# Gated linear attention block: the order of a small copy, two groups of DMA requests and some VectorE work around the chunk boundary

### What is the reference?

```python
def block(x, Wq, Wk, Wv, Wo, Wa, ba, CB, SCB, bias):     # x: 4 x 2048 x 512, 16 heads of 64
    h = layernorm(x)
    q, k, v = elu(h @ Wq) + 1, elu(h @ Wk) + 1, h @ Wv    # 512 -> 1024 each
    a = sigmoid(h @ Wa + ba + 2.0)                        # one decay per token and head
    # scan over the tokens, per head:
    #   S = a*S + k v^T;  z = a*z + k;  out = (q S) / (q z + eps)
    x = x + out @ Wo
    return x + (layernorm(x) @ CB.T) * (SCB / 127) + bias
```

### Which lines change?

ScalarE copies pc behind the relu and exp of q unit 1 (and in the opening behind the v copy of half 1 of the second step). SP asks for the product rows of each half as soon as that half's inputs are free: half 1 before the decays are stored in the step with b = 1, half 0 directly behind the decay rows. On VectorE the gate's decays go ahead of the scaled q, x_lo(0) goes ahead of the masking of half 0, the statistics and moments move around the q products, and the scan of D half 0 goes behind the second q product. In the opening the second pair's x rows are loaded earlier, two weight splits move, and TensorE does the k and v units of half 1 ahead of the first state update. The state updates stay eight operations of 65 columns.

```diff
             for n, u in enumerate(order):        # SP, opening
                 for kt in range(KT):
                     sp.dma_start(raw[KT * n + kt], slab(u)[:, kt, :]).then_inc(raw_loaded[n], 16)
+                if n == 2:
+                    sp.wait_ge(stats_ready, 1)
+                    for s in range(2):
+                        sp.wait_ge(xnT_ready[s], 1)
+                        sp.dma_start(xt[s][:, :], x_rows[C * (2 + s):C * (2 + s) + C, :]).then_inc(x_loaded[s], 16)
...
-                def spread_products(r, n):
+                def products(r, n):
+                    wait(sp, qs_ready[r], one[0 - r])
+                    wait(sp, pc_ready, one[0])
...
-                if b == 1 and exists(i + 3):
+                if b == 1 and exists(i + 3) and exists(i):
                     load_rows()
                 if exists(i - 2):
                     store_rows(1, i - 2, one[-2])
+                if b == 1 and exists(i):
+                    products(1, this)
                 if gates:
                     store_decays()
                     if not exists(i):
                         sp.wait_ge(w_lo_ready, KT)
                     spread_decays(0, coming)
+                    products(0, coming)
                     if exists(i + 3):
                         load_columns()
                 if b == 0 and exists(i + 2):
-                    if second:
-                        store_norm()
                     spread_norm()
-                if exists(i - 1):
-                    sp.wait_ge(qs_ready[1], one[-1])
-                if exists(i):
-                    sp.wait_ge(qs_ready[0], one[0])
-                    sp.wait_ge(pc_ready, one[0])
-                    spread_products(1, this)
-                if exists(i + 1):
-                    spread_products(0, coming)
+                if b == 0 and exists(i):
+                    products(1, this)
+                if b == 0 and exists(i + 1):
+                    products(0, coming)
...
-                if second:                        # ScalarE
-                    split_hi(4)
                 if gates and not first:
                     exp_logits()
+                if second:
+                    split_hi(5)
                 if exists(i):
                     k1_parts()
-                    if second:
-                        split_hi(5)
                     copy_v(1)
+                if second:
+                    chunk_decay(-1, None, 32, None)
...
                     q_parts(0)
-                    if not first:
-                        chunk_decay()
                     q_parts(1)
                     if first:
                         split_hi(3)
-                        chunk_decay()
+                        split_hi(4)
+                    else:
+                        chunk_decay(i, one, c32[1], c32[0])
                     copy_v(0)
...
-                for r in (1, 0):                  # VectorE
-                    if exists(i - r):
-                        masked(r)
+                if exists(i - 1):
+                    masked(1)
+                if gates and not first:
+                    x_lo(0, pairs[1], xT_in[:, :, tokens(0)])
+                if exists(i):
+                    masked(0)
+                if second:
+                    split_lo(5)
+                    elu_k(1, 0)
                 if gates and not first:
                     logit_sums()
                 if exists(i):
                     state(0)
+                if gates and not first:
+                    decays()
                 for r in (1, 0):
                     if exists(i - r):
                         scaled_q(r)
-                if gates and not first:
-                    x_lo(0, pairs[1], xT_in[:, :, tokens(0)])
-                    decays()
-                if second:
-                    x_stats(x16[1])
-                    dve.wait_ge(stats_ready, pairs[1])
-                    x_moments(pairs[1])
-                    split_lo(4)
...
-                    elu_q(0, 0)
-                    decay_matrix(0)
                     if normal:
                         x_stats(x16[2])
                         dve.wait_ge(stats_ready, pairs[2])
                         dve.wait_ge(norm_stored, x16[0])
+                    elu_q(0, 0)
+                    if normal:
+                        x_moments(pairs[2])
                     elu_q(1, 1)
                     if first:
                         split_lo(3)
-                    if normal:
+                        x_stats(x16[2])
+                        dve.wait_ge(stats_ready, pairs[2])
                         x_moments(pairs[2])
+                        split_lo(4)
+                    decay_matrix(0)
...
+                opening = isinstance(i, int) and i == 0     # TensorE
+                if opening:
+                    k1_unit()
+                    v1_unit()
                 if exists(i):
                     delta(0)
...
-                if exists(i):
+                if exists(i) and not opening:
                     k1_unit()
                     v1_unit()
```

More of the change, by code:

```diff
@@ L463, in load_rows @@
                         sp.wait_ge(stats_ready, pairs[1])
-                        if not exists(i):
-                            sp.wait_ge(xnT_ready[s], 1)
                         sp.dma_start(xt[s][:, :], x_rows[bass.ds(later, C), :]).then_inc(x_loaded[s], 16)
@@ L491, in step @@
                 gates = b == 1 and exists(i + 1)
-                second = isinstance(i, int) and i == 0
                 if isinstance(i, int) and i == NC - 3:
                     output_weights()
-                if b == 0 and exists(i + 2) and not second:
+                if b == 0 and exists(i + 2):
                     store_norm()
@@ L731, in copy_v, with chunk_decay @@
                         .then_inc(v_ready[r], 1)
[L733 to L737, removed]
-                    if exists(i):
-                        act.wait_ge(pbc_loaded[1], c32[0])
-                        wait(act, state_ready[1], one[-1])
+                def chunk_decay(n, counted, products0, products1):
+                    held = slice(0 if exists(n + 1) else GH, PT if exists(n) else GH)
+                    if exists(n + 1):
+                        act.wait_ge(pbc_loaded[0], products0)
+                        if exists(n):
+                            act.wait_ge(state_ready[0], counted[0])
+                    if exists(n):
+                        act.wait_ge(pbc_loaded[1], products1)
+                        wait(act, state_ready[1], counted[-1])
                     act.activation(pc[:, held, :], pbc[:, held, L - 1:C:L], ACT.Copy).then_inc(pc_ready, 1)
@@ L776, in step @@
                         split_hi(3)
-                        chunk_decay()
+                        split_hi(4)
+                    else:
+                        chunk_decay(i, one, c32[1], c32[0])
                     copy_v(0)
                 elif b == 1 and exists(i):
-                    chunk_decay()
+                    chunk_decay(i, one, None, c32[0])
                     rows_hi(1, 0)
@@ L1051, in step @@
                         x_lo(1, pairs[1], xT_in[:, :, tokens(1)])
-                    elu_k(1, 0)
+                    if not second:
+                        elu_k(1, 0)
                 if exists(i - 1):
@@ L1058, in step @@
                     decay_matrix(1)
-                    if second:
-                        split_lo(5)
                     weighted_v(1, one[0], one[-1], o)
```

### Where does the old version spend its time?

How to read it: one execution, slowest core, us unless ns; L and a number is a source line. 1 busy time by engine, 2 the same in 40 slices (tenths; PEclk the granted TensorE clock), 3 DMA queues, 4 the chain that set the end, 5 groups by cost and what they waited for, 6 DMA issues and landing times. The chain is left out here.

```text
span 2185.2 us, 71079 instructions
## 1 busy us (share of the span) xinstructions
PE 2043.6 (94%) x28424; PEld 1762.4 (81%) x28424; DVE 1481.9 (68%) x3308; ACT 667.8 (31%) x1288; POOL 358.0 (16%) x367
## 2 busy tenths in 40 slices
PE   5899999999999899999989999999799999999998
PEld 4788888888888788888878888888678888888887
DVE  6667776777777677777777777777655555555554
ACT  4333333333333333333333333333311111111111
POOL 1211111122111113211112321111000000000000
PEclk9999999999999999999999999999999999999999
DMA  6233333333323333332433333334333333333332
GB/s 194 80 84 83 87 88 106 95 101 99 85 85 103 90 100 101 94 87 83 109 86 106 104 83 87 91 103 116 108 109 113 108 110 115 115 115 115 114 111 77
DMA packets 204592, 220.81 MB, mean 101 GB/s; under 512 B 31360, under 2 KB 146560, under 8 KB 204544
## 3 DMA queue, kind: packets, MB, share of 16 engines
q1 hardware_dynamic: 204544, 220.13, 34.4%
HBM read 168.59 MB, written 51.44 MB: 101 GB/s over the span
## 5 line engine op out<-in xcount | busy, mean ns | idle before, releaser
L1204 PE MATMUL G<-w_hi,xT_hi 128*128 128x512 f32 x1024 | 409.3, 400 | 6.9 <-DVE xT_lo L835 4.4
L1204 PE MATMUL G<-w_lo,xT_hi 128*128 128x512 f32 x1024 | 401.6, 392 | 0.0
L1204 PE MATMUL G<-w_hi,xT_lo 128*128 128x512 f32 x1024 | 400.2, 391 | 0.0
L1204 PE MATMUL G<-xT_hi,w_hi 128*128 128x256 f32 x1024 | 289.6, 283 | 1.2 <-DVE w_lo L842 1.2
L1204 PE MATMUL G<-xT_lo,w_hi 128*128 128x256 f32 x1024 | 289.8, 283 | 0.0
L1204 PE MATMUL G<-xT_hi,w_lo 128*128 128x256 f32 x1024 | 289.8, 283 | 0.0
L697 ACT ACTIVATE relu_t<-G 128x512 f32<-128x512 f32 x256 | 152.8, 597 | 406.5 <-PE G L1204 406.5
L1204 PEld LDWEIGHTS G<-w_hi,xT_hi 128*128 128x128 f32 x1024 | 193.7, 189 | 49.1 <-DVE xT_lo L835 4.8
L1204 PEld LDWEIGHTS G<-w_hi,xT_lo 128*128 128x128 f32 x1024 | 193.4, 189 | 41.9
L1204 PEld LDWEIGHTS G<-w_lo,xT_hi 128*128 128x128 f32 x1024 | 193.8, 189 | 35.8
L925 DVE SCALAR_TENSOR_TENSOR qT<-exp_t,relu_t 128x512 f32<-128x512 f32 x128 | 96.3, 753 | 176.6 <-issue 94.8
(11 more groups left out here) (131 smaller groups left out, 3678.9 us busy)
## 6 DMA issues: line engine op xcount, KB each, us to landing
abc<-decay_rows SPq DMA_DIRECT2D x256, 128.0 KB, 3.5
pbc<-product_rows SPq DMA_DIRECT2D x256, 128.0 KB, 3.5
attn_rows<-attn SPq DMA_DIRECT2D x512, 64.0 KB, 2.0
at_rows<-attn_rows SPq DMA_DIRECT2D x64, 512.0 KB, 3.4
xt<-in_x SPq DMA_DIRECT2D x64, 256.0 KB, 3.0
x_in<-in_x SPq DMA_DIRECT2D x64, 256.0 KB, 3.5
out_rows<-xt SPq DMA_DIRECT2D x64, 256.0 KB, 2.0
xT_in<-in_xT SPq DMA_DIRECT2D x31, 512.0 KB, 4.6
```

The lines of the kernel that those rows point to most:

```text
L1204: made = nc.tensor.matmul(to, lhs, rhs, start=(n == 0), stop=(n == len(passes) - 1))
```

### How long did it take before?

| what | value |
|---|---|
| time, median of 3 runs | 2180.26 us (2179.45 to 2181.51) |
| the profiled execution | 2187.04 us, its span 2185.2 us |
| PE busy | 2043.6 us (94%) |
| DVE busy | 1481.9 us (68%) |
| ACT busy | 667.8 us (31%) |
| POOL busy | 358.0 us (16%) |
| DMA | 220.81 MB, 101 GB/s over the span |
| PE busy in 0 to 80 us | 53.6 us |
| PE busy in 80 to 1640 us | 1450.3 of 1560 us |
| PE busy in 1640 us to the end | 539.6 of 546 us |

### What was predicted before the run?

TensorE was taken to set the pace in the attention stage, idling mainly in two waits, for kT and for S. Removing 52, 30 and 8 us (opening) from 2180.3 gave 2090 us, range 2072 to 2122.

### Did it help?

Change in run time: -4.2%.

The changed kernel takes 2089.88 us (median of 4 runs, 2087.45 to 2093.16); the kernel before took 2180.89 us beside it (2179.45 to 2184.15). The ratio is 0.9582, 95% interval 0.9562 to 0.9602. The forecast was 2090 us.

The account below looks back on a forecast made before the run.

Parts of the forecast that it names:

- its two waits at the pair boundary: Attention stage, 80 to 1640 us: TensorE's scores wait 66.7 us for kT copies, DS 34.1 us for VectorE's S.
- The sum: Whole kernel: 2180.3 - 52 - 30 - 8 = 2090 us; nothing else removed, second stage untouched.
- the kT wait: Scores on TensorE waiting for ScalarE's kT copies: 58.5 us at stake after the opening, 52 taken as gain.
- the S wait: State update DS on TensorE waiting for VectorE's S: 34.1 us at stake, 30 taken as gain.
- The opening gives 8 us: Opening: the 8.21 us wait at 37.22 is filled by k and v units; a weight wait may replace it.
- The products land by 900: Pair's end: one half's products leave before the decay round trip, the other is issued about 896, landed by 900.
- Both have one cause: Pair's end: product rows reach ScalarE at 901.85; it waits 5.33 us at the pc copy, delaying kT and S.
- The prediction's own account of S: VectorE, pair's end: q product about 3.5 us earlier, D scan of 1.22 us fits, S ends near 904.8, before DS.
- The strongest way to a slower kernel: Products late behind scaled q, D scan lengthens DS wait about 0.6 us in 31 pairs: about 2199 us; slower chance 0.03.

### Why was the prediction right, and where its account was not?

The main cause: at the end of every pair ScalarE stood at a tiny copy, pc, waiting 5.33 us for product rows from DRAM, with the q exponentials, a v copy and the kT copy behind it in its queue; TensorE then waited for kT (66.7 us in the whole run) and for the state S (34.1 us). The change ends nearly all of both: 7.2 us of the first and none of the second are left, ScalarE's own waits at pc fell from 181.1 to 23.4 us, and the execution is 91.0 us shorter (2180.89 to 2089.88). With pc copy, product requests and VectorE order all put back the kernel lost all but 8.3 us of it. The Trainium skill, page "PSUM — Partial Sum Buffer", section "Engine vs sequencer instructions", states that ScalarE's and VectorE's queues are strictly first in, first out; the trace agrees: before, the relu of q unit 1 began 0.14 us after the pc copy (901.99 against 901.85), 1.04 us after the transposes began; ahead of the copy it begins 2.64 us before them (933.67 against 936.31).

- *TensorE sets the pace, and its two waits at the pair boundary are nearly all that can be won.* Right: they were 91.9 of the 109.7 us that it idled between 80 and 1640 us. Its count of matmuls is unchanged, and the stretch from 600 to 1120 us went from 487.83 to 519.60 us busy.
- *The sum: 52 us of the kT wait, 30 us of the S wait, 8 us of the opening, 90 us.* Right in total, in part by errors that cancel, which is luck. After the opening the kT wait fell from 57.8 to 3.2 us and the S wait from 34.1 to none, 88.7 us and so 7 us more than forecast; but waits without a named releaser grew by 8.5 us (4.8 before DS, 3.5 before NUM, 0.2 before the scores), and TensorE's busy time fell by 5.7 us, two terms that the sum had at nothing. The mean granted clock was 0.989 in the profiled execution before and 0.993 after; how much of the 5.7 us it explains is not shown.
- *The opening gives 8 us: its kT wait of 8.21 us is filled, and a weight wait may take its place.* The size was right, 8.3 us where the opening alone was changed, but by another sum. A kT wait of 3.31 us stays, since ScalarE now makes four more weight splits (29.71 to 31.89 us) before it copies v and kT; in the first 80 us the kT waits fell from 8.9 to 4.0 us. Nor did a weight wait come: two that were there, 3.7 us in all (TensorE for w_lo), went. The 4.9 and 3.7 us make most of the 9.1 us that TensorE is busier there.
- *The products land by 900, about 1 us before the transposes begin at 900.95, because their requests leave earlier.* Right, and in the way forecast. In the changed kernel the products are there 1.05 us before the transposes. The last two requests begin 4.91 us before them (931.40 against 936.31) and are out 3.46 us before them; in the kernel before all four began 4.86 us before them and were out only 1.91 us before. What the prediction did not see is that VectorE's new order does the same by itself. With the requests alone put back the decays were stored 11.61 us before the transposes (9.82 in the kernel before), the products still landed 0.93 us ahead, and the kernel took 2094.7 us (ratio 0.9574, against 0.9582 for the whole change); with VectorE's order alone put back they landed 1.31 us ahead and it took 2092.3 us (0.956). The kT wait was 7.2 us in both. Only with both put back did the products land late, 1.35 us after the transposes began, and the kernel took 2110.2 us (0.9668). In the changed kernel the early decays are not even used: they are ready at 924.53 us and stored from 927.05 us, 9.26 us before the transposes, later than in the kernel before.
- *"Both have one cause", the late products.* It holds for how the waits arise; the experiments show that they do not end together. With the pc copy alone put back in front of q unit 1, the products landed 0.87 us before the transposes and the kT wait was 12.3 us, but the S wait was 25.8 us and the kernel took 2117.7 us (0.9699): the exponentials behind the copy still came late, and DS was due 1.65 us earlier, because the scores no longer waited. With the pc copy moved and nothing else of the steady part, the S wait was 0.6 us and the kT wait 32.0 us. With only the opening changed the two were 64.3 us (kT) and 33.4 us (S). So the moved copy takes the S wait and half of the kT wait, the early landing most of the kT wait and a quarter of the S wait. The two overlap: moving the copy is worth 64 us as the first step (0.9962 to 0.9668) and 26 us as the last (0.9699 to 0.9582). The prediction's own account of S, a q product about 3.5 us earlier and S ready before DS, was right: the product comes 3.81 us earlier, counted from the transposes, and S ends 3.63 us after they begin (forecast 3.85).
- *The strongest way to a slower kernel: the queue waits for the scaled q, the products land late, and the D scan lengthens the S wait to 2199 us.* The first part came true: the requests for the products of half 1 wait for the scaled q and hold up the store of the decays by 2.5 us (924.53 to 927.05). The products landed ahead of the transposes all the same. Nor did the D scan in its new place cost anything against the old order: with the copy in its old place vw began 1.23 us after the q product ended, as in the kernel before, where the moments and an idle stretch of 0.87 us stood between them.

What stays open: the margin is small. S ends at 939.94 us, DS begins at 940.07; whether S would hold DS up if the D scan took longer was not tried. Early landing by the requests alone, with the copy and VectorE's order both in their old places, was not run; nor were the moves on VectorE taken apart, nor those of the opening. The origin of the 8.5 us of waits without a releaser was not followed; of the 7.7 us before DS, 7.4 us lie between 80 and 250 us.

### What carries over to other kernels?

A short instruction that waits for a transfer costs its engine's queue, not its own 0.23 us: list what stands behind it, and move it behind everything that does not need its result. When a change has several parts aimed at one late arrival, take each out alone and also together: here two parts were each enough, so taking out either one alone changed nothing, and taking out both cost 19 us. Two waits that begin with the same late transfer can need different remedies; look at which engine's chain ends each of them.

### What was not expected of the hardware?

Several of VectorE's operations on two operands in SBUF took longer while GpSimd worked. In the changed kernel GpSimd normalised xT_in from 903.14 us to 912.66 us; the D scan that began just before that took 1.22 us and the one within 1.89 us, and vw took 1.13 instead of 0.70 us. Not every one did: the q product at 906.58 us took 0.69 us, as elsewhere.

```profile
902.71 1.22 DVE L1022 TENSOR_TENSOR_SCAN D<-abc,eye 128x512 f32<-128x512 f32 x1
904.01 1.13 DVE L938 TENSOR_TENSOR vw<-v,D 128x520 f32<-128x520 f32 x1
...
907.18 1.89 DVE L1022 TENSOR_TENSOR_SCAN D<-abc,eye 128x512 f32<-128x512 f32 x1
```

```profile
903.14 4.86 POOL L610 TENSOR_TENSOR xT_in<-xT_in,bias_b 128x256 f32<-128x256 f32 x4 [13.20 <-DMA bias_b<-norm_rows]
908.08 4.58 POOL L614 TENSOR_TENSOR xT_in<-xT_in,bias_b 128x256 f32<-128x256 f32 x4
```

The kernel before has the same (scans of 1.22 us and, beside GpSimd's work, 1.89 us), so it is no part of the gain. The Trainium skill, page "SBUF — State Buffer", section "Who interferes with whom", states that a VectorE instruction with two SBUF inputs contends with a GpSimd instruction that reads SBUF, and that issue order decides who blocks. The trace agrees that they contend, and the scan grew by 0.67 us, less than one GpSimd operation's mean of 1.2 us; who blocked whom was not followed.

In the opening TensorE waits 3.31 us and does 32 small matmuls; the stretch behind them shows a granted clock of 0.50, that is 1.2 GHz, and matmuls of 128x512 took 0.63 us there and 0.39 us once it was back at 2.4 GHz. So behind the wait that is left the changed opening also has slower matmuls. The columns are those of the table by stages:

```profile
33.80:36.00 2.20, 2.20 (x8) 1.81 (x6) 2.20 (x3) 1.20 (x3) 0.00 (x0) 0.50 0.57 187
```
